# Graph-attention masks: comparisons that yield 0x7F or 0x80, and a minus mask shifted out of the plus mask

**Trace summary.** One profiled execution on the slowest core, in us unless ns is written; L12 is line 12 of the kernel. 1 busy time (PEld: TensorE's weight loads), 2 busy tenths in 40 slices (PEclk: granted clock), 3 DMA queues, 4 the chain that ended last, 5 costly groups with the idle time before them and its releaser, 6 DMA issues.

```text
span 2504.0 us, 95006 instructions
## 1 busy us (share of the span) xinstructions
PE 2149.1 (86%) x35416; PEld 2113.3 (84%) x35416; DVE 2291.4 (92%) x3154; ACT 2038.6 (81%) x2227; POOL 396.0 (16%) x284
## 2 busy tenths in 40 slices
PE   3740199999999999999999999999999999999997
PEld 2530199999999999999999999999999999999997
DVE  6668699999999999999999999999999999998885
ACT  2533498888888898988888888889888888899986
POOL 0017400111111111101111111110111111111111
PEclk9985599999999999999999999999999999999999
DMA  7844565666666675656765666666666676553222
GB/s 254 282 162 165 202 209 188 196 196 191 223 193 190 196 234 184 212 180 192 229 200 188 189 224 192 199 193 201 225 192 194 197 226 191 187 160 108 75 74 78
DMA packets 369590, 474.01 MB, mean 189 GB/s; under 512 B 17920, under 2 KB 282624, under 8 KB 369408
## 3 DMA queue, kind: packets, MB, share of 16 engines
q1 hardware_dynamic: 365056, 454.34, 57.6%
q0 software_dynamic: 4352, 16.78, 1.8%
HBM read 445.16 MB, written 25.89 MB: 188 GB/s over the span
## 4 chain that ended last, share of the span: by engine, by line
issue 81%; POOL 9%; DVE 3%; PE 3%; DMA 2%; DVEq 1%; POOLq 0%; ACT 0%; SPq 0%; ACTq 0%
POOL accs L324 3%; DMA out_dram<-osb 2%; POOL num L333 2%; DVE nat L493 2%; PE acc L691 1%; POOL num L336 1%; PE tp L671 1%; POOL accs L327 1%; POOL cfs L321 1%; POOL mask L301 1%; PE acc L678 1%; POOL osb L341 1%; DVE wslot L583 0%; DVE osb L469 0%; DVEq L469 0%
## 5 line engine op out<-in xcount | busy, mean ns | idle before, releaser
L411 ACT ACTIVATE mask<-srep,wslot 128x1024 fp8e5<-128x1024 f32 x1760 | 1866.3, 1143 | 263.6 <-PE acc L735 245.5
L735 PE MATMUL acc<-wslot,mask 128*128 128x130 f16 x32768 | 1985.9, 222 | 79.8 <-DVE mask L620 78.6
L735 PEld LDWEIGHTS acc<-wslot,mask 128*128 128x128 fp8e5 x32768 | 1940.9, 98 | 88.9 <-issue 88.1
L617 DVE SCALAR_TENSOR_TENSOR mask<-mask,adjT 128x512 uint32<-128x512 uint32 x1024 | 787.1, 769 | 113.7 <-ACT mask L411 56.1
L620 DVE SCALAR_TENSOR_TENSOR mask<-mask,wslot,adjT 128x512 uint32<-128x512 uint32 x1024 | 838.3, 819 | 0.0
L336 POOL TENSOR_TENSOR num<-num,rden 128x512 f32<-128x512 f32 x32 | 45.4, 1419 | 1747.1 <-DVE rden L640 1747.1
L493 DVE TENSOR_SCALAR nat<-raw 128x2048 uint8<-128x2048 int32 x256 | 311.9, 1219 | 1.3 <-DMA raw<-in_adj_dram 1.3
L608 DVE TENSOR_SCALAR mask<-srep,wslot 128x1024 uint8<-128x1024 f32 x288 | 219.7, 763 | 0.0
L728 PE MATMUL acc<-zerob 128*128 128x1 bf16 x192 | 34.4, 179 | 192.0 <-ACT accs L429 138.4
L728 PEld LDWEIGHTS acc<-zerob 128*128 128x128 bf16 x192 | 21.8, 114 | 195.5 <-issue 194.4
L499 DVE TENSOR_SCALAR adjT<-tp 128x1024 uint16 (+1 forms) x256 | 174.8, 683 | 6.8 <-PE tp L671 6.3
(11 more groups left out here) (79 smaller groups left out, 403.3 us busy)
## 6 DMA issues: line engine op xcount, KB each, us to landing
raw<-in_adj_dram SPq DMA_DIRECT2D x516, 512.0 KB, 4.7
wslot<-pack SPq DMA_DIRECT2D x516, 265.0 KB, 2.9
srep<-srow SPq DMA_DIRECT2D x33, 512.0 KB, 5.1
pack<-wslot SPq DMA_DIRECT2D x16, 530.0 KB, 3.2
pack<-raw SPq DMA_DIRECT2D x16, 530.0 KB, 3.5
adjT<-in_x_dram SPq DMA_DIRECT2D x4, 2048.0 KB, 17.9
osb<-in_x_dram POOLq DMA_DIRECT2D x8, 1024.0 KB, 8.1
out_dram<-osb POOLq DMA_DIRECT2D x8, 1024.0 KB, 7.4
```

Source lines behind the costliest of these rows:

```text
L411: ins = act.activation(cm[:, :, b].bitcast(f8), srep[:, odd, :], ACT.Relu, bias=kd[:, 2 * k + b:2 * k + b + 1], scale=HUGE, saturate=False)
L617: dve.scalar_tensor_tensor(out=minus, in0=plus, scalar=FLIP, in1=edges, op0=ALU.bitwise_xor, op1=ALU.bitwise_and)
L735: ins = pe.matmul(group(i), rows, wts[:, 2 * k + b, m, :], start=False, stop=False, skip_group_check=True)
```

**Timings so far.**

| what | value |
|---|---|
| time, median of 3 | 2501.52 us (2498.23 to 2501.64) |
| span of the profiled execution | 2504.0 us |
| TensorE matmuls busy | 2149.1 us (86%) |
| VectorE busy | 2291.4 us (92%) |
| ScalarE busy | 2038.6 us (81%) |
| GpSimd busy | 396.0 us (16%) |

**Reference program.**

```python
h = jnp.maximum(_layernorm(x), 0.0)                 # x: 8192 x 256
hw = (h @ W).reshape(8192, 4, 64)                   # 4 heads of 64
e_src = jnp.einsum('nhd,hd->nh', hw, att[:, :64])
e_dst = jnp.einsum('nhd,hd->nh', hw, att[:, 64:])
scores = leaky_relu(e_src[:, None, :] + e_dst[None, :, :], 0.2)
scores = jnp.where(adj[:, :, None] > 0, scores, -jnp.inf)   # adj: 8192 x 8192 int32, about 0.2% set
alpha = softmax(scores, axis=1)
out = x + jnp.einsum('ijh,jhd->ihd', alpha, hw)
```

**Modification.** The comparison now gives 0x7F (sum positive) or 0x80 (not positive) in each byte; the plus mask is its AND with a pattern that keeps the sign bit, and with the edges, so where the sum is negative an edge leaves 0x80, a zero of fp8. The minus mask is the plus mask shifted right by one and ANDed with 0x40. The minus mask of both steps of a pair is made behind the plus mask of the second. The comparisons of VectorE go from 3 to 5 in the first eight steps of a head and from 2 to 4 in each later eight; ScalarE makes as many fewer.

```diff
--- before.py
+++ after.py
@@ -37,7 +37,7 @@
     GW = 2 * G1
 
 
-    DVE_CMP = {True: ((2, 1), (3, 1), (7, 1)), False: ((3, 1), (7, 1))}
+    DVE_CMP = {True: ((1, 1), (2, 1), (3, 1), (5, 1), (7, 1)), False: ((1, 1), (3, 1), (5, 1), (7, 1))}
     BT = 8
     NB = NT // BT
     SLOTT = 2
@@ -48,11 +48,13 @@
     PKB = XB + 4 * METAW
     CT = 4
     NCH = NT // CT
-    HUGE = 2.0 ** 100
+    HUGE = 2.0 ** 80
+    LEAST = 2.0 ** -40
     LEAK = 0.2
     EPS = 1e-5
     BITS = 0x78787878
-    FLIP = 0x7C7C7C7C
+    SIGNS = 0x80808080
+    TWOS = 0x40404040
 
     pack = nc.dram_tensor("pack", [H, NS * NB, P, PKB], u8).ap()
     srow = nc.dram_tensor("srow", [H, N], f32).ap()
@@ -158,7 +160,7 @@
         w_slot = [sem(f"w_slot{k}") for k in range(NS)]
         s_ld = [sem("s_ld0"), sem("s_ld1")]
         cmp_act, cmp_dve = sem("cmp_act"), sem("cmp_dve")
-        masks_rdy = sem("masks_rdy")
+        plus_rdy, masks_rdy = sem("plus_rdy"), sem("masks_rdy")
         steps = sem("steps")
         bank_done = sem("bank_done")
         zero_done = sem("zero_done")
@@ -408,9 +410,9 @@
                         cm = mask[:, tt % NC, 0, :].rearrange("p (f b) -> p f b", b=2)
                         for b in range(2):
                             if (tt, b) not in DVE_CMP[first]:
-                                ins = act.activation(cm[:, :, b].bitcast(f8), srep[:, odd, :], ACT.Relu,
-                                                     bias=kd[:, 2 * k + b:2 * k + b + 1], scale=HUGE,
-                                                     saturate=False)
+                                ins = act.activation(cm[:, :, b].bitcast(mybir.dt.int8), srep[:, odd, :],
+                                                     ACT.Identity, bias=kd[:, 2 * k + b:2 * k + b + 1],
+                                                     scale=HUGE)
                         ins.then_inc(cmp_act, 1)
                         if first and tt == 1:
                             sums_out(g)
@@ -490,7 +492,7 @@
 
                 dve.wait_ge(raw_ld[s], m2 * 32 + 32)
                 dve.wait_ge(tp_rdy, m2 * 2 + (s + 1))
-                dve.tensor_scalar(nat[:, s, :, :], raw[:, s, :, :], 0.0, float(0x3C), ALU.is_gt,
+                dve.tensor_scalar(nat[:, s, :, :], raw[:, s, :, :], 0.0, float(0x7C), ALU.is_gt,
                                   ALU.mult).then_inc(nat_rdy, 1)
 
             def store_T(m2, s):
@@ -522,7 +524,9 @@
             dve.wait_ge(sd_rdy, NR + 2)
             dve.tensor_reduce(cmax, sd[:, H:2 * H, :], AX.X, ALU.max).then_inc(dmax_rdy, 1)
             dve.wait_ge(sT_ps, 1)
-            dve.tensor_copy(sTs[0:NR, :], acc[0:NR, 4, 0:H * P]).then_inc(sT_rdy, 1)
+
+            dve.tensor_scalar(sTs[0:NR, :].bitcast(u32), acc[0:NR, 4, 0:H * P].bitcast(u32), 1, 1,
+                              ALU.logical_shift_right, ALU.logical_shift_left).then_inc(sT_rdy, 1)
             dve.wait_ge(nsq_rdy, 1)
             link(dve.tensor_scalar(cg, wnorm, 1.0, None, ALU.max))
             link(dve.reciprocal(cg, cg))
@@ -554,6 +558,16 @@
 
             hs = meta.rearrange("p h s w -> p (h s) w")
             dd = sd[:, H:2 * H, :].rearrange("p h (s w) -> p (h s) w", w=2 * SLOTT)
+            mag = vv[:, 0, :, :].rearrange("p h (s w) -> p (h s) w", w=2 * SLOTT)
+            sgn = pw.rearrange("p (s w) -> p s w", w=2 * SLOTT)
+            dve.tensor_scalar(sgn.bitcast(u32), dd.bitcast(u32), 31, 31, ALU.logical_shift_right,
+                              ALU.logical_shift_left)
+            link(dve.tensor_scalar(mag.bitcast(u32), dd.bitcast(u32), 0x7FFFFFFF, None, ALU.bitwise_and))
+            link(dve.tensor_scalar(mag, mag, LEAST, None, ALU.max))
+            link(dve.scalar_tensor_tensor(out=mag.bitcast(u32), in0=mag.bitcast(u32), scalar=1,
+                                          in1=sgn.bitcast(u32), op0=ALU.bitwise_or, op1=ALU.bitwise_or))
+            link(dve.tensor_scalar(pat.bitcast(u32), pat.bitcast(u32), SIGNS, None, ALU.bitwise_or))
+            dd = mag
             w4 = 2 * SLOTT
             dve.tensor_scalar(hs[:, :, 0:w4], dd, HUGE, None, ALU.mult)
             dve.tensor_scalar(hs[:, :, w4:2 * w4], dd, -1.0, None, ALU.mult)
@@ -562,7 +576,7 @@
                                  .broadcast_to([P, H * NS * NB, SLOTT, 2])))
             dve.wait_ge(coef_rdy, 1)
 
-            dve.tensor_scalar(coef[:, :, :, 0], coef[:, :, :, 0], 4.0, None, ALU.mult).then_inc(coef_rdy, 1)
+            dve.tensor_scalar(coef[:, :, :, 0], coef[:, :, :, 0], 2.0 ** -12, None, ALU.mult).then_inc(coef_rdy, 1)
             dve.nop().then_inc(g_rdy, 1)
 
             with dve.Fori(0, H * NCH // NPB) as c4:
@@ -606,20 +620,26 @@
                                 dve.wait_ge(steps, n * BT + (tt + 1))
                                 j = w4 + 2 * k + b
                                 dve.tensor_scalar(cm[:, :, b], srep[:, odd, :],
-                                                  words.bitcast(f32)[:, j:j + 1], float(0x7C),
-                                                  ALU.is_gt, ALU.mult).then_inc(cmp_dve, 1)
+                                                  words.bitcast(f32)[:, j:j + 1], float(0x7F),
+                                                  ALU.is_le, ALU.add).then_inc(cmp_dve, 1)
                         dve.wait_ge(cmp_act, n * BT + (tt + 1))
                         if any(c[0] == tt for c in DVE_CMP[first]):
                             dve.wait_ge(cmp_dve, cmps + sum(1 for c in DVE_CMP[first] if c[0] <= tt))
                         plus = mask[:, sl, 0, :].bitcast(u32)
-                        minus = mask[:, sl, 1, :].bitcast(u32)
                         edges = adjT[:, ib % 2, tb * BT + tt, :].bitcast(u32)
-                        dve.scalar_tensor_tensor(out=minus, in0=plus, scalar=FLIP, in1=edges,
-                                                 op0=ALU.bitwise_xor, op1=ALU.bitwise_and)
                         j = 2 * w4 + k
+
+
                         dve.scalar_tensor_tensor(out=plus, in0=plus, scalar=words.bitcast(u32)[:, j:j + 1],
                                                  in1=edges, op0=ALU.bitwise_and,
-                                                 op1=ALU.bitwise_and).then_inc(masks_rdy, 1)
+                                                 op1=ALU.bitwise_and).then_inc(plus_rdy, 1)
+                        if tt % 2 == 1:
+                            for t2 in (tt - 1, tt):
+                                dve.wait_ge(plus_rdy, n * BT + (t2 + 1))
+                                dve.tensor_scalar(mask[:, t2 % NC, 1, :].bitcast(u32),
+                                                  mask[:, t2 % NC, 0, :].bitcast(u32), 1, TWOS,
+                                                  ALU.logical_shift_right,
+                                                  ALU.bitwise_and).then_inc(masks_rdy, 1)
                         if prep:
                             if tt % 4 == 1:
                                 convert(n + NT // 2, tt // 4)
```

**Effect.** Run time went up by 5.4%.

The changed kernel takes 2637.15 us (median of 4, 2637.06 to 2637.79), the kernel before 2500.97 us: ratio 1.0545, 95% interval 1.053 to 1.056, 136 us slower. The forecast was 2510 us with a range of 2450 to 2575.

What follows compares the result with a forecast made beforehand. The prediction took VectorE and TensorE to bind together, with time won only at head starts. It summed 2501.5 + 16 (joined waits) - 10 (VectorE's net gain) + 2 (preparation) = 2510 us, range 2450 to 2575.

Steps and rivals of the forecast that it cites:

- what the operations save and cost: VectorE, whole kernel: one-source minus masks save 265 us, added comparisons cost 195 us and idling 59 us; about 10 us net gain.
- an even step's masks come 0.1 to 0.3 us ahead of TensorE: Between head starts: VectorE finishes an even step some 0.1 to 0.3 us ahead of TensorE, so small waits are possible.
- the head starts: At each head start two mask waits join into a longer one: 0 to 1 us per head, 16 us in the middle.
- ScalarE is not what the steps wait for: In the steps: ScalarE loses 256 comparisons but does not hold the steps up; no time was given for it.
- My strongest rival: Head starts: lighter mask held up less, VectorE ahead by 32 x 1 us, about 2470 us; faster by over 0.2%: 0.38.

**Why the prediction was wrong.**

**The main cause, in numbers.** The change made the kernel 136 us slower, 2637.15 against 2500.97 us. The cause is the order in which it makes the masks: the minus mask of an even step waits until VectorE has made the odd step's comparison and plus mask. With the same instructions, but the even step's minus mask put ahead of the odd step's plus mask, the kernel took 2490.1 us. The four runs make a table:

```
us                                  4 of 16 comparisons   2 of 16 comparisons
                                    on VectorE            on VectorE
minus masks of a pair at its end    2637.15               2580.08
even step's minus mask earlier      2490.1                2472.91
```

The order costs 147 us with the added comparisons and 107 us without, the comparisons 57 us with the paired order and 17 us without. The first column's top value is from another run of the chip, whose kernel before was within 0.6 us.

**Right in the net, by luck: what the operations save and cost.** I said that the one-source minus mask takes 0.43 us in place of 0.69, and it took 0.42 us where nothing held it up. I said that this is about balanced by 256 comparisons and the idle time behind them, a net gain of 10 us. With the even step's minus mask made earlier the kernel was 10 us faster than before, but the two parts are not what I wrote: the one-source mask gave 27.5 us, the comparisons took 17. The sum over busy VectorE time had 265 and 254 us for them. They came to a tenth of that and less, since TensorE, not VectorE, sets the time between head starts: in every second head six stretches of four steps took 46.75 us before, 46.74 with the one-source mask, and 46.74 with the added comparisons too.

**Wrong: that an even step's masks come 0.1 to 0.3 us ahead of TensorE.** This is the step that failed. I saw that the pairing delays the first step's masks, priced it at 0 to 1 us for each head, and looked for its cost at the head starts. It costs 0.56 us in each four steps between head starts, 3.35 us in the six such stretches of a head, 94 us in the 28 heads with adjacency work; the other 1.1 us that such a head became longer lie in its first and last steps. The chain that sets it starts at the transposes: VectorE's store of the transposed adjacency waits for them, and the next pair's masks stand behind the store. From the start of the store to the next pair of TensorE it was 3.6 us, and with TensorE's lead of 0.57 us 4.19 us from one pair's start to the next, against 3.7 us of matmuls. The even step's masks were ready 0.2 us after TensorE was done with the pair before, not 0.1 to 0.3 us ahead, and TensorE started 0.5 us late. The forecast gives no terms for its 0.1 to 0.3 us, so which of them it had wrong cannot be told. Such a count must hold that TensorE has no transposes between these two pairs, only its 3.7 us of matmuls, that 0.4 us pass from the end of the transposes to the start of the store, and 0.3 us from the end of a minus mask to TensorE's start. With the store of every second stretch made two steps later, so that it stands in the chain in one of two turns only, the kernel took 2588.76 us, 48 less. In the last four heads, which have no transposes and no store, the changed kernel's TensorE ran 960 matmuls behind a head's start without a gap.

**Right only with the added comparisons on VectorE: that ScalarE is not what the steps wait for.** In the changed kernel's steady stretches from 1356 to 1399 us no mask waits for ScalarE. But in pairs the even step's masks wait for the odd step's comparisons as well. With the added comparisons given back to ScalarE, VectorE waited 0.76 us for it in the pair, and the kernel took 2580.08 us. So the paired order needs the added comparisons on VectorE to hide ScalarE's time, and has no room for them in VectorE's own chain.

**Partly right: the head starts.** I said that the two waits at a head's start join into a longer one and cost 0 to 1 us for each of 32 heads. They joined into one of 5.16 us, with half clock behind it (0.50 granted, which is 1.2 GHz, for some 3 us). But only every second head had a long wait, such as the one of 3.23 us, in the kernel before; in its first six steps these lost nothing on average, and the others 1.2 us. In the changed kernel two one-source minus masks took 3.40 us there, beside a GpSimd multiplication of 2.27 us and an addition of 1.17 us, against 0.76 us elsewhere. By the Trainium skill, "SBUF — State Buffer", section "Who interferes with whom", a VectorE operation in a mode that uses both port pairs and GpSimd block each other for the whole instruction, and a VectorE operation with two SBUF inputs contends with a GpSimd one that reads SBUF. The trace agrees with the first if the one-source mask runs in such a mode, which no run here shows.

So the lighter mask isn't spared there. My strongest rival was that it would be held up less and VectorE be ahead by a microsecond more at each head start, 2470 us. It fails on that reason. The kernel with the one-source mask alone did take 2472.91 us, but its mask beside GpSimd took 2.05 us, 1.6 us over its normal time, where the two-source one took 2.42 us, 1.7 us over its own. What that kernel gained at the start of every second head was 1.8 us: its two waits were shorter (0.96 and 2.39 us against 1.48 and 3.23), and the clock did not fall behind them, so that 96 matmuls took 5.95 us against 6.97. That the shorter work brought VectorE there earlier is the likely reason for the shorter waits; no run separates it from the rest.

**What to carry to other kernels.**

An operation off the books of busy time can still be on the chain: before grouping two steps' results, follow what the first step's result now waits for, back to the instruction that the consumer itself releases, and compare that ring with the consumer's own time for what it holds, not with an average over the loop. When every engine's idle time grows at once, look for such a ring before you look for load. Fill the idle time behind an operation with the one that the consumer needs first: comparison, even step's minus mask and odd step's plus mask in that order filled the 0.2 us for which VectorE stood idle behind the comparison, and the kernel took 147 us less. A saving on an engine that doesn't set the pace is not worth its busy time: 265 us of VectorE's were worth 27.5 us here.

**What the runs showed of the hardware.**

- A one-source uint32 operation with a shift and an AND over 128 x 512 took 0.42 us, and two in a row started 0.34 us apart, against 0.69 us for the two-source one, whose starts stand 0.60 us apart. A comparison of 128 x 1024 into every other byte took 0.75 us.
- ScalarE's comparison with a plain multiply-add into int8 took 1144 ns, the one with Relu into fp8 1143 ns. The matmuls kept their pace of 7.5 us for 128 with the new mask bytes.
- TensorE stood still for 3.3 to 4.4 us at the first matmul of every second head in all of the kernels, and the profile names nothing that it waited for. It falls on the turn of the loop over pairs of heads or of the loop over blocks around it. At head 28, the first of the last block, which the program reaches without turning back, the stop is missing in all of them. No run took a loop away, so its cause stays open.
- Behind a wait of 3.23 us TensorE's granted clock was 0.55 for 3.2 us in the kernel before (1.00 would be 2.4 GHz). Behind one of 2.39 us, in the kernel with the one-source mask alone, it stayed at 1.00.
